# Attention and mixture-of-experts block: scatters of the last two batches placed elsewhere among GpSimd's sends, and the mean negated on VectorE

### Which function is being tuned?

```python
def attn(x, W):                                  # x: 16 x 512 x 128, W: 128 x 384
    q, k, v = jnp.split(x @ W, 3, axis=-1)
    scores = jnp.triu(jnp.einsum('bqd,bkd->bqk', q, k) / jnp.sqrt(128), k=0)
    scores = jnp.where(scores == 0, MASK_NEG, scores)
    return jnp.einsum('bqk,bkd->bqd', jax.nn.softmax(scores, axis=-1), v)

def ffn(x):                                      # 4 groups of 2 experts, F = 256
    # each token goes to the group of its highest macro score; within the group
    # both experts are weighted by their normalised sigmoid scores
    gate = silu(jnp.einsum('td,edf->tef', xf, gate_w))
    up = jnp.einsum('td,edf->tef', xf, up_w)
    return jnp.einsum('te,tef,efd->td', w, gate * up, down_w)

x = x + attn(layernorm(x), W)
x = x + ffn(layernorm(x))
```

### What was edited?

The mean is negated by one more VectorE instruction a batch, so that GpSimd's normalise adds the negated mean where it subtracted the mean; its multiplication by 1/sqrt(variance + eps) stays. In the expert stage the four scatters of batch 14 stood behind the send of slot 4, and now stand ahead of the first send; the four of batch 15 stood together behind the send of slot 9, and now follow the sends of slots 5, 6, 7 and 8, one each.

```diff
-    MEAN, RSTD, WGT, TOKEN, RW = D, D + 1, D + 2, D + 4, D + 8
+    NEGMEAN, RSTD, WGT, TOKEN, RW = D, D + 1, D + 2, D + 4, D + 8
...
-        LN1, MEAN1, RES, X1, LN2, PICK, WEIGHT, COUNT = 4, 5, 2, 6, 9, 7, 8, 2
+        LN1, MEAN1, RES, X1, LN2, PICK, WEIGHT, COUNT = 4, 5, 2, 6, 10, 7, 8, 2
...
-            def scatter(n):
+            def scatter_tile(n, i):
+                nc.gpsimd.indirect_dma_start(
+                    out=scratch, out_offset=bass.IndirectOffsetOnAxis(ap=place[n.buf][:, i:i + 1], axis=0),
+                    in_=row[n.buf][:, i, :], in_offset=None).then_inc(scattered[n.buf], 16)
+
+            def scatter_ready(n):
                 pool.wait_ge(place_step, n.count(2, 2))
                 pool.wait_ge(weighted, n.count(WEIGHT, WEIGHT))
                 pool.wait_ge(tokens_noted, n.count(1, 1))
                 pool.wait_ge(rstd2, n.count(1, 1))
+
+            def scatter(n):
+                scatter_ready(n)
                 for i in range(NT):
-                    nc.gpsimd.indirect_dma_start(
-                        out=scratch, out_offset=bass.IndirectOffsetOnAxis(ap=place[n.buf][:, i:i + 1], axis=0),
-                        in_=row[n.buf][:, i, :], in_offset=None).then_inc(scattered[n.buf], 16)
+                    scatter_tile(n, i)
...
-                nc.gpsimd.tensor_scalar(yn[s.buf][:, :], rt[:, 0:D], rt[:, MEAN:MEAN + 1], rt[:, RSTD:RSTD + 1],
-                                        ALU.subtract, ALU.mult).then_inc(yn_done, 1)
+                nc.gpsimd.tensor_scalar(yn[s.buf][:, :], rt[:, 0:D], rt[:, NEGMEAN:NEGMEAN + 1], rt[:, RSTD:RSTD + 1],
+                                        ALU.add, ALU.mult).then_inc(yn_done, 1)
...
             for s in range(2, AHEAD):
                 normalise(Turn(R2, 0, s))
+            scatter(Turn(R1, 0, B - 2))
             for s in range(3 * R2 - AHEAD):
                 normalise(Turn(R2, 0, s + AHEAD))
                 send(Turn(R2, 0, s))
-                if s == 4:
-                    scatter(Turn(R1, 0, B - 2))
-                if s == 9:
-                    scatter(Turn(R1, 0, B - 1))
+                if s == 5:
+                    scatter_ready(Turn(R1, 0, B - 1))
+                if 5 <= s < 5 + NT:
+                    scatter_tile(Turn(R1, 0, B - 1), s - 5)
...
-                    nc.vector.bn_aggr(row[n.buf][:, i, MEAN:RSTD + 1], st2[:, i, :]).then_inc(ln2_stats, 1)
+                    nc.vector.bn_aggr(row[n.buf][:, i, NEGMEAN:RSTD + 1], st2[:, i, :]).then_inc(ln2_stats, 1)
...
                 nc.vector.tensor_scalar(row[n.buf][:, :, RSTD], row[n.buf][:, :, RSTD], LN_EPS, None,
                                         ALU.add).then_inc(ln2_stats, 1)
+                nc.vector.tensor_scalar(row[n.buf][:, :, NEGMEAN], row[n.buf][:, :, NEGMEAN], -1.0, None,
+                                        ALU.mult).then_inc(ln2_stats, 1)
```

### Where does the old version spend its time?

How to read it: one execution, slowest core, us unless ns; L and a number is a source line. 1 busy time by engine, 2 the same in 40 slices (tenths; PEclk the granted TensorE clock), 3 DMA queues, 4 the chain that set the end, 5 groups by cost and what they waited for, 6 DMA issues and landing times. The chain is left out here.

```text
span 427.2 us, 9742 instructions
## 1 busy us (share of the span) xinstructions
PE 382.8 (90%) x2315; PEld 301.3 (71%) x2316; DVE 312.9 (73%) x1384; ACT 226.8 (53%) x577; POOL 278.2 (65%) x305
## 2 busy tenths in 40 slices
PE   5488989999999999777897979999999999999980
PEld 4245767777777777655785868887888787888860
DVE  3298989999998888864785736777777777777760
ACT  3356768788888886423642425444444444444420
POOL 4179757888888877577167575666665666566631
PEclk9979989999999999885997969999999999999996
DMA  9901121322222110120011111111112111111100
GB/s 246 283 25 51 50 65 61 100 87 82 84 82 78 53 51 29 39 68 26 7 40 60 45 47 44 50 44 51 38 51 65 51 38 47 38 47 44 34 25 6
DMA packets 36883, 25.96 MB, mean 61 GB/s; under 512 B 4711, under 2 KB 34792, under 8 KB 36848
## 3 DMA queue, kind: packets, MB, share of 16 engines
q1 hardware_dynamic: 31840, 16.69, 14.0%
q0 software_dynamic: 4192, 8.66, 5.8%
q10 hardware_dynamic: 816, 0.20, 0.3%
HBM read 16.40 MB, written 9.33 MB: 60 GB/s over the span
## 5 line engine op out<-in xcount | busy, mean ns | idle before, releaser
L506 POOL DMA_INDIRECT out_dram<-outb,rowin x67 | 71.1, 1061 | 81.1 <-DVE outb L1127 56.6
L1108 DVE TENSOR_TENSOR hl<-bank,hh 128x512 fp32r<-128x512 f32 x67 | 46.3, 692 | 53.6 <-ACT hh L652 53.4
L446 POOL DMA_INDIRECT sorted_rows<-row,place x64 | 63.1, 986 | 17.6 <-issue 16.8
L1371 PE MATMUL bank<-wds,hh 128*128 x268 | 73.6, 326 | 1.0 <-DVE outb L1127 1.0
L1320 PE MATMUL bank<-wguh,yh 128*128 x134 | 66.7, 498 | 0.0
L641 ACT ACTIVATE yh<-bank 128x128 fp32r<-128x128 f32 x67 | 18.6, 278 | 83.1 <-PE bank L1333 83.0
L1116 DVE SCALAR_TENSOR_TENSOR hid<-act_g,rowin,bank 128x256 f32<-128x256 f32 x134 | 57.9, 473 | 2.1 <-PE bank L1322 2.0
L646 ACT ACTIVATE act_g<-bank 128x512 f32<-128x512 f32 x67 | 40.1, 598 | 35.5 <-PE bank L1322 35.5
L500 POOL TENSOR_SCALAR yn<-rowin 128x128 f32<-128x128 f32 x67 | 53.4, 797 | 5.4 <-DMA rowin<-sorted_rows 1.9
L1322 PE MATMUL bank<-wguh,yl 128*128 x134 | 54.9, 410 | 0.0
L1371 PEld LDWEIGHTS bank<-wds,hh 128*128 128x128 f32 x268 | 51.8, 193 | 4.3 <-issue 1.2
(11 more groups left out here) (163 smaller groups left out, 860.2 us busy)
## 6 DMA issues: line engine op xcount, KB each, us to landing
rowin<-sorted_rows SPq DMA_DIRECT2D x67, 68.0 KB, 1.8
xin<-in_L_attn_x_dram SPq DMA_DIRECT2D x16, 256.0 KB, 2.7
xres<-in_L_attn_x_dram SPq DMA_DIRECT2D x16, 256.0 KB, 2.6
out_dram<-outb,rowin POOLq DMA_INDIRECT x67, 2.4
wgu<-in_L_ffn_gate_w_dram SPq DMA_DIRECT2D x4, 256.0 KB, 6.0
wgu<-in_L_ffn_up_w_dram SPq DMA_DIRECT2D x4, 256.0 KB, 5.9
wd<-in_L_ffn_down_w_dram SPq DMA_DIRECT2D x4, 256.0 KB, 6.1
sorted_rows<-row,place POOLq DMA_INDIRECT x64
```

What stands on the lines that cost most here:

```text
L446: nc.gpsimd.indirect_dma_start(out=scratch, out_offset=bass.IndirectOffsetOnAxis(ap=place[n.buf][:, i:i + 1], axis=0), in_=row[n.buf][:, i ...
L506: nc.gpsimd.indirect_dma_start(out=out_d.rearrange("b s d -> (b s) d"), out_offset=bass.IndirectOffsetOnAxis(ap=rowin[s.buf][:, TOKEN:TOKE ...
L1371: last = nc.tensor.matmul(ps_out[:, 0:2 * D], hi, wdc, start=c == 0, stop=c == NC - 1)
```

### What were the times without the change?

| what | before |
|---|---|
| time, median of 3 runs | 427.53 us (427.49 to 429.65) |
| profiled execution: its time, its span | 429.26 us, 427.2 us |
| busy share of the span: TensorE, VectorE, ScalarE, GpSimd | 90%, 73%, 53%, 65% |
| 60 to 175 us (attention), busy of 115.0 us: TensorE, VectorE, GpSimd | 114.14, 103.81, 95.23 us |
| 300 to 400 us (experts), busy of 100.0 us: TensorE, VectorE, GpSimd | 99.09, 72.08, 61.94 us |
| granted TensorE clock in 213-224, 224-235, 235-246, 246-256, 256-267 us | 1.00, 0.71, 0.98, 0.66, 1.00 |
| one normalise (L500), one send (L506), one scatter (L446) on GpSimd, mean | 797, 1061, 986 ns |

### What was expected?

From about 205 us on TensorE's matmuls bound the kernel; 427.5 - 11.3 (two scatter blocks) + 0.7 (waits at later scatters) + 0.7 (negation) = 417.6 us, range 415.8 to 420.2.

### What happened to the run time?

Run time went down by 2.6%.

The changed kernel takes 416.62 us, median of 4 runs (414.63 to 417.78), against 427.51 us (427.42 to 429.65) for the kernel before on the same chip: a ratio of 0.974, with a 95% interval of 0.969 to 0.980. The span of the profiled execution is 415.7 us (its time 417.78 us), 11.5 us less than before.

A forecast was written before the change was run, and what follows sets the result against it.

The forecast's parts named there:

- two costs of 0.7 us: Added to the time: waits at the scatters behind sends 5 to 8, and VectorE's negation in its stage, 0.7 us each.
- 11.3 us for the two blocks: Expert stage, slots 4 to 9 and 9 to 13: two scatter blocks cost 5.4 + 5.9 us, all on the path to the end.
- The clock loss: Behind TensorE's waits of 3.1 to 3.2 us for yn, the granted clock fell to 0.71 and 0.66, costing the rest.
- The first block fits into GpSimd's idle time before the first send: GpSimd's idle 8.0 us: 4 x 1.26 + 0.8 us for slot 5's normalise fits with some 2 us over.
- 0.7 us for the four later scatters: Scatters behind sends 5 to 8: GpSimd lags 2.9 us, normalises finish some 2 us ahead; about 0.7 us of waits.
- an addition in place of a subtraction should not matter: GpSimd's normalise: adding the negated mean instead of subtracting the mean should not matter; no time counted.
- 0.7 us for VectorE's negation: Stage where TensorE has the full share and VectorE some 10% to spare: sixteen negations of 0.16 us, counted as 0.7 us.
- The way to some 428 us: Each negation holds up its batch 0.39 us (6.2 us), clock lost once at slots 11 to 14 (5.5 us); slower 0.02.

### Why was the prediction right?

The forecast was 417.6 us with a range of 415.8 to 420.2; the time is 416.62 us. The main cause of the gain is the one it named: each block of four scatters on GpSimd, 4 x 1.26 us, held up the normalise of one slot, TensorE stood still for 3.1 to 3.2 us, and ran at half clock for some microseconds behind that. The nine slots around the two blocks (from the send of slot 4 to that of slot 13) took 38.27 us before and take 26.74 us now: 11.53 us less, as much as the two profiled spans differ (11.5 us). With the new placement alone, the mean subtracted as before, they took 27.48 us.

That the number came so near is partly luck. The sum had a net gain of 9.9 us, 11.3 us less two costs of 0.7 us. Neither cost shows in the traces, which is 1.4 us too little gain; but the medians differ by 10.9 us, 0.6 us less than the two traced executions, and that makes up for part of it. The pieces, in the order of the sum:

- **11.3 us for the two blocks, read from the distance of the sends.** Right, measured 11.53. With only the second block put back behind the send of slot 9, its four slots took 4.5 us more, the five slots before them none: the blocks are separate costs. In the trace of the kernel before they were 5.65 and 5.88 us against the changed kernel. About 6.5 us were waiting and 5.0 us clock: with idle time filled by matmuls whose result nobody used, the transposes came as late as before but the granted clock stayed at 1.00, where the kernel before had 0.71 and 0.66, and the two stretches shrank from 20.4 and 17.9 us to 17.9 and 15.3 us. The Trainium skill, TensorE: Matmul & The Clock Gate, section What's actually happening, says that a clock gate follows how busy the engine has recently been. The trace with the filled waits agrees with that.

- **The clock loss was treated as certain; it is not.** In the kernel before with only the mean negated and added, TensorE had two waits of 2.7 us. Behind the first the granted clock was 0.59 for three microseconds, behind the second 1.00, and the second block cost 3.0 us where the first cost 4.3. The forecast took one traced execution for all of them; at 429.26 us it was one of the two long ones among five of the kernel before (the other took 429.65 us, three took 427.4 to 427.5 us). The medians differ by 10.9 us, and in a second measurement of both kernels by 11.3 us.

- **The first block fits into GpSimd's idle time before the first send.** Right, with more room than the forecast 2 us: 4.0 us stayed idle, and 2.9 us with the subtraction put back. The forecast took 0.8 us off for the normalise of slot 5, which in the kernel before lies ahead of the 8.0 us already; the shorter normalises gave the rest.

- **0.7 us for the four later scatters, since a turn of 3.4 us is longer than a slot of 3.0.** The forecast let GpSimd fall behind by 2.9 us against a head start of some 2 us, which makes 0.9 us rather than 0.7. The term is wrong for this kernel, and the step that failed is the sentence that an addition in place of a subtraction should not matter. The normalise fell from 797 to 440 ns, a turn of send, scatter and normalise takes 2.94 us, and GpSimd keeps up: TensorE does not wait there at all. With the subtraction put back, everything else as in the changed kernel, a turn took 3.35 us and the nine slots 27.48 us: the 0.74 us that the sum had, but for the kernel with the subtraction. In time that could not be resolved: that kernel took 416.38 us, measured at another time, and the ratios to the kernel before beside each, 0.980 (0.977 to 0.984) with the subtraction and 0.974 (0.969 to 0.980) with the addition, overlap, so the addition's worth beyond the 0.7 us in the trace stays open. The addition alone, with the scatters in their old blocks, took 0.996 (0.993 to 1.000) of the time of the kernel before.

- **0.7 us for VectorE's negation.** Too much. The instruction takes 164 ns, but TensorE sets the pace of the attention stage. GpSimd's instruction that makes 1/sqrt(variance) of the second layer norm comes right behind the negation, once a batch; eight batches of it took 156.61 - 78.75 = 77.86 us before and 156.84 - 79.00 = 77.84 us after. With the scatters moved but no negation they took 77.71 us, and in a second trace of the changed kernel 77.75 us. The first two figures are from these two pairs of rows of GpSimd's timeline, first of the kernel before, then of the changed kernel:

```profile
78.75 1.05 POOL L437 TENSOR_TENSOR row<-row,halfneg 128x4 f32<-128x4 f32 x1
...
156.61 1.05 POOL L437 TENSOR_TENSOR row<-row,halfneg 128x4 f32<-128x4 f32 x1
```

```profile
79.00 1.04 POOL L437 TENSOR_TENSOR row<-row,halfneg 128x4 f32<-128x4 f32 x1
...
156.84 1.05 POOL L437 TENSOR_TENSOR row<-row,halfneg 128x4 f32<-128x4 f32 x1
```

- **What is left** of the profiled difference: 0.50 us gained ahead of the first send, 0.3 us between slot 13 and the last but one, and 0.9 us lost in the last slot (2.93 us between its send and the one before, against 2.05 us), whose matmuls ran at half clock in that execution. A second trace of the changed kernel had that slot at 2.04 us, like the kernel before.

The way to some 428 us that the forecast had named as the strongest against it, a negation that holds up every batch and a clock lost at the late scatters, did not come about: the batches kept their pace (77.84 against 77.86 us for eight), and the granted clock was 1.00 at the late scatters.

### What carries over to other kernels?

Price a burst on a helper engine by the distance between repeated events on the critical path (here the sends of every slot), not by the wait alone: the two waits were about 6.5 us here, the distance 11.5. Where part of that distance is lost clock, read it from more than one execution, since the clock was not lost behind every wait. Put such a burst where the helper idles, or one piece a turn if the turn then still fits into the period of the limiting engine; add up the turn from its instructions after the change, with any that the change makes faster or slower. An operation swapped for an equivalent one on GpSimd can change its duration by nearly half, so it belongs in the sum.

### What did the runs show of the hardware?

GpSimd's instruction of 128x128 f32 with two operations and two per-row operands took 797 ns as subtract and multiply and 440 ns as add and multiply; the durations held in every run that had the one (means of 793 to 797) or the other (442 to 444). Why, no run shows.

Behind idle times of TensorE of 2.7 us the granted clock fell once (0.59 over the next 3 us) and once not at all in the same execution, and fell once more (0.57) in the kernel with only the second block put back; after 3.1 and 3.2 us it fell both times in the one trace of the kernel before. While matmuls filled most of the idle time (0.5 and 0.7 us were left) it stayed at 1.00.
